# Four transformer layers on one core: bias additions of the middle layers that also wait for the gate weights, and a last down product in two parts

### What does this kernel compute?

```python
# second layer, feed-forward (xf: tokens by 512, E = 8 experts of rank R = 16)
base = einsum('bsd,od->bso', x, W_base) + b_base
gate = softmax(xf @ W_gate.T)
thr = sigmoid(xf @ W_thr + b_thr[0]) * 0.125
w = where(gate - thr[:, None] >= 0, gate - thr[:, None], 0)
w = w / where(sum(w) == 0, 1, sum(w))
h = einsum('nd,erd->ner', xf, A_w)
out = base + 2.0 * einsum('ner,ne,eor->no', h, w, B_w)
...
# fourth layer, feed-forward (dq1, dq2: 1376 by 512, dq3: 512 by 1376, blockwise quantized and dequantized weights)
h = silu(x @ dq1.T) * (x @ dq2.T)
out = h @ dq3.T
```

### What was edited?

In `biased`, the step `xb` of each half waits for the step `hw` of the same half as well as for `xn1`. In `swiglu`, the first down product (`b == 0`) is issued in two parts into one bank: the 30 matmuls of chunks 0 to 9, and then the 3 of chunk 10. Before the first part PE waits for the split of chunk 9's down weights, for the low parts of `hs` of pairs 0 to 18 and for `hid` of pair 19. Before the second it waits for chunk 10's weights and for the low part of pair 20. The low part of the last pair (21, second half of the tokens) is waited for only at `b == 4`. Since the products now start while `gates` is still being finished, `down_bank` starts the turn through the banks at the pair of `k = 19` instead of at the pair of `k = 18`.

```diff
                 for j in J:
                     yield at("pool", "xb", t, j)
                     pool.wait_ge(s_const, 16 * 9)
-                    waits(pool, t, ("dve", "xn1", j))
+                    waits(pool, t, ("dve", "xn1", j), ("dve", "hw", 0))
                     pool_s[t].done(pool.tensor_tensor(x[t][j], x[t][j], bias_b[:], ALU.add), ("xb", j))
...
+        def down_bank(b):
+
+            return ps[:, TURNS + (2 * (len(order) % PAIRS) + b) % (2 * PAIRS)]
...
             def downs():
+
+                def part(b, chunks):
+                    half, j = divmod(b, HALF)
+                    return product(pe, down_bank(b), [[hs[0:rows[c], a, c, half, j * P:(j + 1) * P] for a in (0, 1)] for c in chunks],
+                                   [[w3[0:rows[c], a, c] for a in (0, 1)] for c in chunks], first=chunks[0] == 0, last=chunks[-1] == NH - 1)
+
                 for b in range(N_BATCH):
                     yield DOWN_AT + DOWN * b
                     if b == 0:
+                        pe.wait_ge(s_low, 1 + turn_index["rest", NH - 2])
+                        pe.wait_ge(s_hlow, len(order) - 3)
+                        pe.wait_ge(s_hid, len(order) - 2)
+                        part(b, range(NH - 1))
                         pe.wait_ge(s_low, 1 + turn_index["rest", NH - 1])
-                        pe.wait_ge(s_hlow, len(order))
-                    if b >= 2 * PAIRS:
-                        pe.wait_ge(s_x, b - 2 * PAIRS + 1)
-                    half, j = divmod(b, HALF)
-                    product(pe, ps[:, TURNS + b % (2 * PAIRS)], [[hs[0:rows[c], a, c, half, j * P:(j + 1) * P] for a in (0, 1)] for c in range(NH)],
-                            [[w3[0:rows[c], a, c] for a in (0, 1)] for c in range(NH)]).then_inc(s_down, 1)
+                        pe.wait_ge(s_hlow, len(order) - 1)
+                        i = part(b, range(NH - 1, NH))
+                    else:
+                        if b == HALF:
+                            pe.wait_ge(s_hlow, len(order))
+                        if b >= 2 * PAIRS:
+                            pe.wait_ge(s_x, b - 2 * PAIRS + 1)
+                        i = part(b, range(NH))
+                    i.then_inc(s_down, 1)
...
-                    dve.tensor_tensor(resid[:, b], ps[:, TURNS + b % (2 * PAIRS)], resid[:, b], ALU.add).then_inc(s_x, 1)
+                    dve.tensor_tensor(resid[:, b], down_bank(b), resid[:, b], ALU.add).then_inc(s_x, 1)
```

### What did one profiled run look like?

How to read it: one execution, slowest core, us unless ns; L and a number is a source line. 1 busy time by engine, 2 the same in 40 slices (tenths; PEclk the granted TensorE clock), 3 DMA queues, 4 the chain that set the end, 5 groups by cost and what they waited for, 6 DMA issues and landing times.

```text
span 1909.4 us, 26245 instructions
## 1 busy us (share of the span) xinstructions
PE 1749.2 (92%) x8645; PEld 1437.3 (75%) x8645; DVE 1465.2 (77%) x2540; ACT 1067.7 (56%) x2555; POOL 1076.6 (56%) x960
## 2 busy tenths in 40 slices
PE   6877899999999999887789899999999999989899
PEld 4656778887888878775556778888888888778777
DVE  6985798999989995577746788888888888868620
ACT  5335677877878776541453465554655555546520
POOL 7666575565645656454313476676866767536600
PEclk9899899999999999998879899999999999999999
DMA  3011121111211111120001111211111101012111
GB/s 133 1 50 52 45 66 56 50 45 50 67 56 50 45 50 45 60 60 1 20 25 56 33 40 40 55 34 39 45 45 39 39 34 39 24 50 66 59 38 39
DMA packets 54136, 88.07 MB, mean 46 GB/s; under 512 B 9009, under 2 KB 15793, under 8 KB 53745
## 3 DMA queue, kind: packets, MB, share of 16 engines
q1 hardware_dynamic: 54000, 86.39, 15.0%
HBM read 75.62 MB, written 10.75 MB: 45 GB/s over the span
## 4 chain that ended last, share of the span: by engine, by line
PE 23%; DVE 22%; issue 17%; POOLq 16%; POOL 11%; ACT 6%; DVEq 5%; DMA 1%; SPq 0%; ACTq 0%
POOLq L284 9%; DVE b_st_u L211 7%; POOLq L282 6%; PE c_ps L66 5%; PE e_ps L66 5%; DVEq L212 3%; POOL d_roped L1108 3%; PE b_ps_o L66 3%; PE b_ps_job L66 3%; ACT b_st_sign L192 2%; POOL d_pt_sign L281 1%; POOL d_wo L1113 1%; PE d_ps_job L66 1%; PE a_ps L66 1%; POOL d_wq L1113 1%
## 5 line engine op out<-in xcount | busy, mean ns | idle before, releaser
L66 PE MATMUL b_ps_o<-b_wo,b_oT 128*128 128x512 f32 x768 | 190.9, 399 | 19.3 <-DVE b_oT L1355 19.3
L66 PE MATMUL d_ps_o<-d_wo,d_oT 128*128 128x512 f32 x768 | 194.8, 403 | 12.3 <-DVE d_oT L1354 12.3
L281 POOL TENSOR_SCALAR b_pt_sign<-b_pt_sign 128x512 f32<-128x512 f32 x112 | 80.9, 722 | 205.0 <-ACT b_pt_sign L273 194.7
L66 PE MATMUL d_ps_job<-xnT,d_wq 128*128 128x512 f32 x768 | 194.9, 407 | 1.7 <-DVE d_rot_b L1364 1.6
L66 PE MATMUL b_ps_job<-xnT,b_wq 128*128 128x512 f32 x768 | 190.1, 400 | 5.1 <-DVE b_qT L1355 5.0
L66 PEld LDWEIGHTS b_ps_o<-b_wo,b_oT 128*128 128x128 f32 x768 | 145.6, 191 | 55.1 <-DVE b_oT L1355 25.1
L66 PEld LDWEIGHTS d_ps_o<-d_wo,d_oT 128*128 128x128 f32 x768 | 146.1, 192 | 51.5 <-DVE d_oT L1354 18.5
L211 DVE SCALAR_TENSOR_TENSOR b_st_u<-b_st_sign,b_st_u 128x512 f32<-128x512 bf16 x182 | 177.3, 974 | 9.5 <-issue 0.9
L1108 POOL TENSOR_TENSOR d_roped<-d_rot_a,d_rot_b 128x512 f32<-128x512 f32 x80 | 103.6, 1294 | 139.8 <-DVE d_rot_b L1364 139.8
L66 PEld LDWEIGHTS b_ps_job<-xnT,b_wq 128*128 128x128 f32 x768 | 142.7, 191 | 36.2 <-issue 7.4
L66 PEld LDWEIGHTS d_ps_job<-xnT,d_wq 128*128 128x128 f32 x768 | 144.7, 194 | 32.9 <-issue 2.3
(11 more groups left out here) (359 smaller groups left out, 4349.6 us busy)
## 6 DMA issues: line engine op xcount, KB each, us to landing
b_raw<-in_wq_dram SPq DMA_DIRECT2D x32, 256.0 KB, 2.6
b_raw<-in_wo_dram SPq DMA_DIRECT2D x32, 256.0 KB, 2.8
d_raw<-in_wq_dram SPq DMA_DIRECT2D x32, 256.0 KB, 2.6
d_raw<-in_wo_dram SPq DMA_DIRECT2D x32, 256.0 KB, 2.7
e_nat<-dequantized SPq DMA_DIRECT2D x30, 256.0 KB, 2.9
b_st_v<-in_quantized_dram SPq DMA_DIRECT2D x13, 256.0 KB, 3.0
dequantized<-b_st_u SPq DMA_DIRECT2D x13, 256.0 KB, 3.0
a_ctx_in<-in_ctx_dram SPq DMA_DIRECT2D x8, 256.0 KB, 5.1
```

Source lines behind the costliest of these rows:

```text
L66: i = pe.matmul(out, a, b, start=first and t == 0, stop=last and t == len(terms) - 1)
L281: pool.tensor_scalar(sign, sign, 0.5 * NF4_RISES[k], 0.0 if k else 0.5 * sum(NF4_RISES[:14]) - 1.0, ALU.mult, ALU.add)
```

### How long did it take before?

| | us |
|---|---|
| median of three runs | 1912.05 (1905.26 to 1916.05) |
| profiled execution, its own time | 1911.37 |
| its span, first to last instruction | 1909.4 |
| PE busy | 1749.2 (92%) |
| DVE busy | 1465.2 (77%) |
| ACT busy | 1067.7 (56%) |
| POOL busy | 1076.6 (56%) |

### Did it help?

Run time went down by 0.64%.

| | before | after |
|---|---|---|
| median | 1913.19 us (20 runs, 1905.26 to 1918.98) | 1901.1 us (20 runs, 1894.32 to 1909.23) |
| profiled execution, its own time | 1911.37 | 1905.6 |
| its span | 1909.4 | 1903.6 |

The ratio is 0.9936, with a 95% interval from 0.9925 to 0.9947. The kernel is 12.1 us faster, 0.64%. The prediction was 1901.5 us, faster by over 0.5%.

The account below looks back on a forecast made before the run. The kernel was taken as bound by engines in turns, with gate-chain DVE instructions held by POOL's additions; 3.68 + 3.36 + 1.86 = 8.90 us, with the clock 10.6, gave 1901.5 us, range 1896 to 1908.

Parts of the forecast that it names:

- The gate chain: Stage c: DVE instructions held by POOL's bias additions are freed, gaining 3.68 us in the first half, 3.36 in the second.
- The clock: PE's clock falls less after shorter idle times: 1.0 us first half, 0.3 second, 0.4 at the end, together 1.7.
- the sum: Both gate chains and the last down product, 3.68 + 3.36 + 1.86 = 8.90 us; with the clock 10.6.
- The cover of the tables: First half: PE's `base` product covers tables (lines 1993, 1994) held beside moved additions; cost nothing, at most 1.3 us when fast.
- The sign that I had named for this: First half: the split at line 2080 is done before PE's `base` product is.
- Line 2101: Second half: this DVE group step, due at 904.7, comes just behind the additions ending near 904.3; cost nothing.
- The end: Stage e: the first down product starts at 1841.16 instead of 1843.02, gaining 1.86 us, plus about 0.4 from the clock.
- Nothing takes up the shift: After stage c, stages d and e wait for what it leaves; nothing with a fixed time absorbs the gain.
- only the end counts: Rival, 8%: gate chains held by something else, or shift absorbed before stage d; gain 1.9 to 2.5, time about 1910.
- slower: Rival, 3%: the clock between 940 and 1110 us falls more; doubled loss costs up to 22 us, time 1925.

Follow-up runs that it names:

- scratch additions: Changed kernel plus four POOL additions of 128 by 512 per half on an unused tile, where the bias additions used to run: 1905.48 us, ratio 0.9961.
- memsets: Changed kernel plus four POOL memsets of 128 by 1536 per half, where the bias additions used to run: 1906.05 us, ratio 0.9968.
- the later wait: Changed kernel, first-half bias additions waiting for the split of line 2080, second-half copy of line 2096 made a reduction: 1900.69 us, ratio 0.9939.
- fillers: Changed kernel plus 11 matmuls where PE waits at the end: 1895.99, then 1900.75 us; also with first-half additions later and a reduction for the copy: 1899.32.

### Why was the prediction right?

**The gate chain.** The step stands with its size. 3.68 and 3.36 us were forecast; PE's idle times fell from 6.42 to 2.71 and from 4.74 to 1.36, which is 3.71 and 3.38. That POOL's running instruction was the cause had been read from durations only; the scratch additions and memsets show it. They also correct what I wrote at the start, that the engines meet only at semaphores: the chain loses 2.5 us to additions that nothing in it waits for. And not every instruction of the chain is of the kinds held, `TENSOR_REDUCE` and `RECIPROCAL` run free.

**The clock.** Here a size was off. For the first half I had put 1.0 us, because I expected the clock to fall in half of the executions after an idle time of 2.74 us. It did not fall in any of the seven profiles with that idle time: the transposes took 0.65 or 0.66 us and the `base` product 3.04 or 3.05. It did fall after 3.04, 3.58, 4.05 and 5.22 us, in the two halves of the runs with scratch instructions (the `base` product took 4.39, 4.19, 4.33 and 4.15 us). From the start of the transposes to `ffn` the changed kernel takes 3.87 us instead of 5.68, so the clock gave 2.2 and the held tables took 0.4 back. From the first chain to the second the gain is 33.95 - 28.51 = 5.44 us, where the sum had 4.68. In the second half it is 28.11 - 24.43 = 3.68, where the sum had 3.36 + 0.3.

**The cover of the tables.** I costed the held tables at nothing at the slow clock and at most 1.3 at the fast one. They cost the 0.41 us that PE waits for line 2080, which the later wait gave back. The sign that I had named for this, the split done before the `base` product, was not there: the split ended at 871.40, the product at 871.14.

**Line 2101.** I had costed it at nothing behind a slow clock, and in the clock's term as held by the additions, so that 0.3 of the second half's 1.6 us come through. So it was. The line ends at 904.03, with POOL's last addition (903.99). That is 11.26 us after the start of the second chain, against 14.94 before: 3.68 us, the whole gain of this half. The copy ahead of it, line 2096, was held for 1.22 us, which I had not named. It cost nothing: with the copy free, line 2101 ended after 11.29 us all the same.

**The end.** The start of the down products moved by 2.67 - 0.73 = 1.94 us, forecast 1.86. For the clock I had 0.4, with the argument that the slow stretch ends sooner. That argument was wrong. In the profiled execution of the changed kernel the slow stretch was as long as before, and the first product took 10.64 us instead of 10.14. In three of the five other profiles of this form the clock did not fall at all. The first result came after 12.81 and 12.12 us in the old form (mean of two, 12.5) and after 8.6 to 11.4 in the new (mean of six, 9.6): 2.9 us, where the sum had 2.26. Of these, 1.94 are shown. The other 1.0 is the clock, from two profiles of the old form, in which it fell twice, and six of the new, in which it fell three times. That may be chance, and why it falls there in some executions only stays open.

**Nothing takes up the shift.** From `xn3` to chunk 9's split it is 917.1 to 920.1 us in all eleven profiles, and neither part of the change moves it. (The three with fillers, at 917.1 to 918.3, are among the shortest four. Whether the fillers do that is not shown.) So the rivals "only the end counts" and "slower" are out: the clock in the long stretch was 0.88 against 0.87.

**The sum again**, with measured terms: 9.1 for stage c and 2.9 for the end make 12.0, beside 12.1 measured. The forecast's 10.6 had the chains and the start of the down products right and gave the clock 1.7 us where it was worth about 3, the 1.0 of the end that may be chance among them. The interval of the ratio allows a gain of 10.1 to 14.3 us, so the total cannot decide between 10.6 and 12. That the median came within 0.4 us of the forecast is in part luck: the forecast took 10.6 from 1912.05, and the gain of 12.1 went from 1913.19.

### What carries over to other kernels?

When short VectorE instructions take about a microsecond each, look at what GpSimd runs over them. A GpSimd instruction off the path can lengthen a chain on it without any semaphore between them, and moving it behind the chain costs nothing but what it then lies beside. Look there at once for the next instruction of a held kind, since a wait removed in front of it may only be handed on. And where total times spread by over 0.5%, cut the trace at marks around the edit: such a piece repeated here to 0.13 us, while the work ahead of it, the same in all kernels, spread over 8.3.

### What did the runs show of the hardware?

- A POOL memset (128 by 1536, about 1.4 us each) leaves a DVE instruction with two operands alone (0.16 to 0.19 us) and holds a `TENSOR_SCALAR` of 128 by 4 for 1.15 us, although that writes 4 elements per partition. A POOL addition holds both (up to 1.26 us), and a `COPY` of 128 by 4 (1.22 us). A `TENSOR_REDUCE` with an output of the same size (0.18 and 0.19 us), a `RECIPROCAL` (0.18 to 0.20) and a DVE instruction with one of its two operands in PSUM (0.68 and 0.69 for 128 by 512) were held by neither.
- It works in both directions: POOL's additions take 1.26 us each beside the gate chain, 4.94 together, and up to 1.48 each beside the tables of lines 1993 and 1994, 5.40 together.
- PE's clock stayed at 2.4 GHz over idle times of 2.7 us in stage c, seven times of seven, and fell over those of 3.04 to 6.42 us behind the gate chains of the kernel before and of those with scratch instructions. At the end of the program it fell in three profiles of six with only 1.1 us of idleness directly ahead of the product. In all six PE was busy for the same 2.2 of the 4 us ahead of the split. Neither this nor the length of the last idle time tells whether it falls.
